# Eleven of thirteen frequency chunks in the second stretch, with new positions

## What was changed

The first stretch ends with the column transforms, and the second holds eleven frequency chunks, where the first had three and the second eight. The third begins with the last two, as before. The positions of all stretches are other numbers, and so are the counts of added pairs.

```diff
-CUTS = (0, 7, 15, 22, 28, 45, len(UNITS))
-
-
-SHARES = ((10.7, 19.2, 15, 24, 10, 24.6, 0),
-          (1.2, 85.3, 4.1),
-          (1.3, 26.6, 21.2, 10.5, 36.8, 2.4),
-          (1.1, 48.3, 10.6, 7.7, 41.8, 0.9),
+CUTS = (0, 4, 15, 22, 28, 45, len(UNITS))
+
+
+SHARES = ((9, 31, 25, 33.5, 12.8, 5.2),
+          (1.1, 88, 4.9),
+          (1.8, 26.6, 21.2, 10.5, 36.8, 2.4),
+          (1.1, 48.3, 10.6, 7.7, 41.8, 1.6),
           (0, 122.3, 47.9, 0),
-          (0, 13.2, 129.3, 4.7))
-LAG = (0.034, 0.006, 0.041, 0.043, 0.088, 0.013)
-BEND = (-0.07, -0.61, 0.29, -0.62, -0.28, 0.34)
-SIDE = ((0, 45, 41.4, 6.5),
+          (0, 13.2, 129.3, 5.6))
+LAG = (0.035, 0.047, 0.043, 0.043, 0.084, 0.009)
+BEND = (-0.32, -0.57, 0.08, -0.62, -0.28, 0.34)
+SIDE = ((0, 61.2, 29.3, 6.5),
         (0, 50.5, 48.2, 4.9),
-        (4.1, 48.1, 41.2, 2.7),
+        (4.4, 48.1, 41.2, 2.5),
         (9.6, 44.9, 50.8, 0),
         (1.2, 35.6, 50, 5.4),
-        (3.1, 48.2, 52, 4.6))
-ADDED = (19, 11, 11, 16, 24, 8)
+        (2.5, 48.2, 52, 4.6))
+ADDED = (5, 19, 24, 10, 24, 0)
```

## The computation

```python
# layer 0: scan over 2304 positions, 384 channels, 16 states
h = a_t * h + b_t
y = jnp.einsum('bds,bs->bd', h, c_t)
...
# layer 1
t = jax.nn.relu(gamma * (pooled @ w1.T - running_mean) * jax.lax.rsqrt(running_var + EPS) + beta)
wt = (t @ w2.T + b2).reshape(b * DIM, 1, K, K) * MASK
out = conv_general_dilated(x.reshape(1, b * c, h, w), wt, ..., feature_group_count=b * DIM) + bias
...
# layer 2: the frequency stage is fc1, GELU, fc2 between fft2 and ifft2
xf = jnp.fft.fft2(x, norm='ortho')
freq = jnp.stack([xf.real, xf.imag], axis=-1)
h = jax.nn.gelu(freq @ fc1_w.T + fc1_b, approximate=False) @ fc2_w.T + fc2_b
x = skip1 + jnp.fft.ifft2(jax.lax.complex(h[..., 0], h[..., 1]), norm='ortho').real
out = mlp(layernorm(x)) + x
...
# layer 3
xw = get_window(layer_norm(x)) @ sedenion_full_weight(w_sed)
x = x + (gelu(reverse_window(xw)) @ proj_w + proj_b)
x = x + mlp(layer_norm(x))
```

## Where the time went without the edit

| | before |
|---|---|
| time, median of 3 runs | 8668.78 us (8659.77 to 8676.05) |
| profiled execution's own time | 8671.78 us |
| its span | 8670.0 us |
| TensorE (PE) busy | 6972.5 us, 80% |
| VectorE (DVE) busy | 6738.3 us, 78% |
| ScalarE (ACT) busy | 4285.3 us, 49% |
| mean granted TensorE clock | 0.869 |

### Profiler output for the unedited kernel

One profiled execution on the slowest core, in us unless ns is written; L12 is line 12 of the kernel. 1 busy time (PEld: TensorE's weight loads), 2 busy tenths in 40 slices (PEclk: granted clock), 3 DMA queues, 4 the chain that ended last, 5 costly groups with the idle time before them and its releaser, 6 DMA issues. The chain is left out here.

```text
span 8670.0 us, 82963 instructions
## 1 busy us (share of the span) xinstructions
PE 6972.5 (80%) x29716; PEld 4251.1 (49%) x29716; DVE 6738.3 (78%) x10055; ACT 4285.3 (49%) x6837; POOL 1064.7 (12%) x1262
## 2 busy tenths in 40 slices
PE   5787878888879788797787887788787977878779
PEld 3343335653457424663256533575245742566268
DVE  6999779877897868987799877987789786893041
ACT  2455564456544475355743565445654457533421
POOL 1111111111111111111111111111111111110000
PEclk7888889888889888898898888899888988888889
DMA  2222222122221212222212222212222221121110
GB/s 75 76 72 81 60 56 70 53 66 59 55 71 52 75 46 61 70 58 68 62 56 66 67 58 56 70 50 65 63 56 70 58 73 49 53 69 40 33 31 17
DMA packets 195302, 517.63 MB, mean 60 GB/s; under 512 B 16141, under 2 KB 75195, under 8 KB 189211
## 3 DMA queue, kind: packets, MB, share of 16 engines
q1 hardware_dynamic: 194876, 512.11, 22.0%
HBM read 434.20 MB, written 77.86 MB: 59 GB/s over the span
## 5 line engine op out<-in xcount | busy, mean ns | idle before, releaser
L754 DVE TENSOR_TENSOR_SCAN scan_work<-decay,state,scan_work 128x384 f32<-128x384 f32 x2304 | 2210.5, 1000 | 2.4
L792 PE MATMUL psum<-scan_work,ident 128*128 128x384 f32 x3378 | 1534.6, 568 | 531.7 <-DVE scan_work L739 326.4
L784 POOL COPY state<-scan_work 128x2 f32<-128x2 f32 x1152 | 1038.4, 901 | 6557.6 <-DVE scan_work L754 6557.6
L729 DVE TENSOR_TENSOR scan_work<-delta_u,b_and_c 128x768 f32<-128x768 f32 x1152 | 1090.8, 947 | 472.8 <-PE psum L792 299.0
L688 ACT ACTIVATE decay<-delta,A 128x384 f32<-128x384 f32 x2304 | 1206.0, 602 | 382.5 <-DVE scan_work L754 218.1
L792 PEld LDWEIGHTS psum<-scan_work,ident 128*128 128x128 f32 x3378 | 665.9, 215 | 1167.1 <-DVE scan_work L739 425.3
L734 DVE TENSOR_TENSOR scan_work<-scan_work,b_and_c 128x768 f32<-128x768 f32 x1152 | 1100.0, 955 | 39.5 <-POOL state L784 2.0
L198 ACT ACT_TABLE_LOAD x673 | 863.5, 1283 | 96.0 <-PEq L241 58.3
L1700 PE MATMUL psum<-arena 96*96 96x144 f32 x6016 | 791.0, 290 | 130.5 <-PEq L241 130.5
L1700 PEld LDWEIGHTS psum<-arena 96*96 96x96 f32 x6016 | 772.5, 166 | 198.8 <-issue 176.1
L1468 ACT ACTIVATE arena<-psum,fc1b 128x1104 f32<-128x1104 f32 (+1 forms) x400 | 472.9, 1182 | 344.3 <-PE psum L1434 343.2
(11 more groups left out here) (156 smaller groups left out, 8553.9 us busy)
## 6 DMA issues: line engine op xcount, KB each, us to landing
b_and_c<-bc_scratch SPq DMA_DIRECT2D x384, 768.0 KB, 5.2
arena<-w_hat_scratch SPq DMA_DIRECT2D x8, 2304.0 KB, 13.5
arena<-w_minus_scratch SPq DMA_DIRECT2D x40, 432.0 KB, 4.1
fused_scratch<-gates SPq DMA_DIRECT2D x48, 288.0 KB, 2.9
arena<-fused_scratch SPq DMA_DIRECT2D x8, 1728.0 KB, 10.0
arena<-in_x SPq DMA_DIRECT2D x8, 1728.0 KB, 13.5
spec_in_scratch<-arena SPq DMA_DIRECT2D x48, 288.0 KB, 3.8
arena<-spec_out_scratch SPq DMA_DIRECT2D x16, 864.0 KB, 10.1
```

The source lines that it names most:

```text
L729: nc.vector.tensor_tensor(k.hw[:, n % 3, :, :], piece.du[:, m, :].unsqueeze(1).to_broadcast([128, 2, TT]), k.bc[:, p % 2, 0, :, :], ALU.mu ...
L754: nc.vector.tensor_tensor_scan(k.hw[:, n % 3, sub, :], k.a[:, n % DEEP, sub, :], k.hw[:, n % 3, sub, :], k.state[:, at:at + 1], ALU.mult, ...
L784: nc.gpsimd.tensor_copy(k.state[:, m * NS + 2 * p:m * NS + 2 * p + 2], k.hw[:, n % 3, :, TT - 1]).then_inc(kept, 1)
L792: last = nc.tensor.matmul(piece.acc[m][:, 0:TT], k.t["ident"][:], k.hw[:, n % 3, sub, :], start=p == 0 and sub == 0, stop=p == NS // 2 - 1 ...
```

## Measured

Run time went up by 1.8%.

The changed kernel takes 8827.2 us (median of 4 runs, 8816.45 to 8830.38), against 8667.23 us of the kernel before (median of 4 runs): a ratio of 1.0181, with a 95% interval of 1.0168 to 1.0193. It is 1.8% slower.

The account below looks back on a forecast made before the run. Each stretch was taken as a mixture of engine time and hand-overs, neither engine full. First and second at 171 us each save 6 us per image; net 4.3 us for seven images, 30 us, gives 8640 us (8550 to 8740, 8 in 10).

Parts of the forecast that it names:

- The step that failed: Second stretch: about 144 us of TensorE and 131 of ScalarE, with some 27 us of waits, giving 171 us.
- the prediction's own prices: Three moved chunks: about 32 us of TensorE with inverse transforms; each pair sum about 0.6 us on TensorE, 0.54 on VectorE.
- The sums of pairs: Fourteen sums return from VectorE to TensorE in the first stretch, eight leave TensorE in the second; about 0.6 us each there.
- The first stretch: First stretch: from 196.60 to 171 us, with about 129 us of TensorE, 132 of VectorE and some 39 of waits.
- The third and the rest: Third stretch: thirteen more sums, 7 us of VectorE work, 2 us showing; remaining stretches change little and about cancel.
- The way to slower: First stretch loses only 12 us, second pays 22 us of TensorE: about 8745 us; chance of any slower result 0.33.

## Looking back

### Why the prediction was wrong

The prediction was 8640 us, 0.3% faster; measured were 8827.2 us, 1.8% slower. The main cause is the second stretch: it went from 152.8 to 194.5 us per image where 171 was forecast, and the first gave back 18.2. Nearly half of that rise, 20.5 of 42.6 us in one image, is products that ran at the half clock (1.2 GHz) instead of the full (2.4).

**The step that failed.** The prediction summed TensorE's busy time in the second stretch, 144 us, and put 27 us of waits on it. Measured were 157.1 us busy and 37.3 us idle. The busy time was carried over at a clock that did not stay: the mean granted clock of the stretch went from 0.87 to 0.78. The work itself was not more than forecast. At full speed it grew by 14.4 us; at the mixture of clocks before (122.3 us busy for 105.4 of full-speed work) it would have been 139 us. Products at the half clock instead of the full added 20.5 us, and waits 7.7 where the forecast took 3 off. The 144 is also not what the prediction's own prices add up to: 122.2 us, 32 for the chunks and 0.6 less for each of eight sums are 149.

The trace shows the frequency chunks as a chain between two engines: 45.0 us in which TensorE's weight loads wait for a GELU (29.9 before), 44.9 us in which a GELU waits for TensorE (24.0 before). In or just after such gaps the clock falls: behind one of 2.62 us, six products that had taken 0.90 us took 1.60. The Trainium skill, "TensorE: Matmul & The Clock Gate", section "HAM oscillation — how this bites in real kernels", tells of a kernel whose short bursts of products alternate with waits and whose clock falls at each. The trace here agrees, with waits for ScalarE in place of that kernel's waits for loads, and a clock of 0.78. By slices of 2 us the half clock lasts 85 of 194.4 us, before 39 of 151.8. The clock fell eight times where it had fallen seven times, but stayed down for up to 24 us at a time, where it had been 7 at most. In a run that put back only the first stretch's old places of finish and prepare, the same second stretch took 182.7 us in one image at a clock of 0.86, and 193.7 in another at 0.79, with TensorE busy 144.5 and 156.6 us and idle 38.2 and 37.1: the clock alone makes 11 us. The same wait of 2.62 us was followed by some 3 us of half clock in the one and by some 24 in the other. So the waits do not settle by themselves how long the clock stays down, and what does is open.

**What of it is the cut, and what the positions.** With the cut alone, eleven chunks in the second stretch at the old positions, the kernel was 0.43% slower (0.29 to 0.57): the second stretch took 187.0 us, where 171 was forecast, and the first 165.7. So three chunks cost 34.2 us in the second, and free 26.7 in the first. In one image the price is 21.0 us of products at full speed, 6.3 of the half clock and 7.6 of waits. The two stretches are nearly level, and the larger part of the 1.8% came with the new positions: 8.5 us more per image in the first stretch, and 7.5 more in the second. In the second these go with the clock (0.78 against 0.86), for TensorE's work at full speed is 6.6 us less and its idle time alike (37.3 and 37.1 us). With eight chunks as before and the new positions, the second stretch rose from 152.8 to 168.0 us at a clock of 0.79, with 16 fewer TensorE records and 6 us more busy time. But the clock of the second stretch also changed with the first stretch's positions alone, and took it from 194.5 us to as little as 182.7 in an image. So the 7.5 us are not shown to be the price of its own positions. The prediction had costed the positions only by the work they move, and that is the other part of the failed step.

**The sums of pairs.** The prediction took about 0.6 us on TensorE for a sum returned. The trace of the kernel before counts two records for each identity product (58 records and 30.8 us for the 29 products of the first stretch), so a product took 30.8/29, 1.06 us. With 14 of these the first stretch should have 136 us of TensorE and not 129, and it has 134.4. In the second stretch eight fewer products at full speed were 5 to 6 us less work. But with 19 added pairs there instead of 11 as the only change in the kernel before, this stretch became 6.9 us longer, and the kernel 0.57% (0.40 to 0.73) slower. TensorE was idle for longer there, 36.2 us in one image where it had been 29.5, and ran more at the half clock: 125.3 us busy for about 100 us of full-speed work, where it was 122.3 for 105. A trade of engine time, as the prediction had it, this is not.

**The first stretch.** Forecast were 171 us, measured 174.2, so the level was nearly right, and the busy times too (TensorE 134.4, VectorE 133.2 against 132). But 196.60 us was one image of several: the mean of five is 192.4. The saving of 25.6 us was therefore 18.2.

**The third and the rest.** The prediction added two us for thirteen more sums in the third stretch. VectorE is 5.8 us longer busy there, and the stretch takes 165.1 us as before. Fourth to sixth add 1.2 us; that they cancel was nearly right.

**The way to slower** that the prediction named, a second stretch that pays its full TensorE time against a first that saves 12 us, was the right direction. Its 22 us were too few by 20. (Its 10 us more in each of seven images add up to 8739 us, and not to the 8745 it gave.)

**What stays open.** Which of the first stretch's new positions costs its 8.5 us was not settled. The changed kernel's scan ends some 23 us ahead of the stretch there, and VectorE then waits 15.1 us for ScalarE's last softplus, against 1.8 with all old positions:

```profile
DVE delta L643 <- ACT delta L623: 15.1, 1, 15.1
DVE bn_parts L1097 <- ACT arena L1072: 10.0, 5, 3.0
```

The lines are of one image of the changed kernel. But putting back one set of positions at a time gave 179.5 (places of finish and prepare), 172.5 (bend of the scan), 175.7 (all counts of added pairs) and 194.8 us (unit shares, which delayed the image's load by some 14 us). No one of them alone gives the 8.5 us back. The first stretch also varies with nothing in it changed, from 188.5 to 197.1 us over five images of the kernel before. Nor is it shown which new position but the count brings the rest of the half clock in the second stretch. That stretch also moved from 194.5 to 192.7, 189.0 and 185.4 us when only the first stretch's positions were changed, so differences of a few us there can't be laid to one position.

### What to carry to other kernels

Before moving work into a stretch, look at whether its steps pass back and forth between TensorE and another engine. If they do, the price is read from the waits and the granted clock at the new density, not from busy time per unit of work: here a stretch for which 22 us more of TensorE time were forecast became 34 to 42 us longer. Positions that were chosen together go in and out together: the old unit shares put back alone made the kernel 3.4% slower than before, with the image's load held up by some 14 us in a queue that they reordered. And read several images before taking one stretch's time as the level.

### What the runs showed of the hardware

- The granted clock moved a stretch of the same instructions by 11.0 us within one execution (182.7 us at 0.86, 193.7 at 0.79), with what VectorE and ScalarE had to do unchanged and TensorE's idle time alike (38.2 and 37.1 us). The same idle gap of 2.62 us was followed by some 3 us at the half clock in one image and by some 24 in another.
- Taking work from TensorE can make it longer busy: with eight sums moved from it to VectorE in the second stretch as the only edit, it was busy 125.3 us in one image instead of 122.3, at a granted clock of 0.82 instead of 0.87. With other positions as well it was busy 128.5 us, at 0.79.
- Without the GELU's table loads in the frequency chunks (one run of the changed kernel), ScalarE loaded 4 tables instead of 23 in the second stretch. The stretch fell from 194.5 to 162.0 us, with TensorE's records the same, its clock 0.90 instead of 0.78, and its busy time down by 21 us. Nineteen loads of 1283 ns are 24.4 us of ScalarE. The Trainium skill, "ScalarE: Activation LUTs", section "What ACT_TABLE_LOAD costs", states the same 1283 ns for a load; the trace agrees with its mean of 1283.
